# A vision tower on one core: another order of loads and products at the start, and the last four groups in an order of their own

## The chip, the cores and the metric

The kernel runs on one core of a Trainium2 chip. The metric is the device time of one execution in microseconds. TensorE (PE in the rows) multiplies matrices out of SBUF into PSUM banks, VectorE (DVE), ScalarE (ACT) and GpSimd (POOL) compute element by element, and SyncE (SP) issues most of the DMAs. Each engine runs its own list of instructions in order; semaphores tie the lists together.

## What is computed

The input `x` holds 64 pairs of images of 104 x 104 pixels. The reference has three stages:

```python
# 1. tokens: each image and its four copies shifted by 4 pixels, normed over all of it, then a conv with stride 8
concat = jnp.concatenate((x, lu, ru, ld, rd), axis=1)
normed = (concat - mean) * rsqrt(var + EPS) * gamma[None] + beta[None]
y = conv(normed, W, stride 8) + b                    # 169 tokens of 128 values, for each of 64 images
# 2. a linear attention over the tokens, with a state S (128 x 128) shared by the batch
S = S + LR * jnp.einsum('bd,be->de', vt, kt)         # token after token, the cls token first
out = jnp.einsum('de,be->bd', S, qt)
h = h + outs
# 3. h = h + ffn(layernorm(h)); the ffn adds to columns 128 to 159 alone, which 128 values don't have:
#    it returns its input, and the result is h + layernorm(h)
```

The sums over the token axis make stage 2 serial: each token's state is the state before plus one product. q, k and v come from the layer norm of h.

## The kernel before

**Tokens.** 169 tokens (13 rows of 13 patches) are computed two at a time as a tile of 128 lines (85 tiles), and four tiles make a group (22 groups, the last with one tile). The convolution of a group is 5 shifts of `conv(item)` (lines 467 to 480), each a product of the weights `wt` with `scaled`, the patches of one row of patches times gamma. `scaled` is written by `scale_shift` (391 to 397): row 0 by DVE, rows 1 to 12 by POOL (`scale`, 956), one instruction of 128 x 832 for each row and shift, in a ring of two rows; row r waits until the products that read row r-2 are over. Rows come in by `load_row` (403). Shifts 3 and 4 of a row read the offsets that came with the row before.

**Image statistics.** Mean and variance over each image are needed only afterwards: `bn_stats` of DVE over `images`, which comes in by chunks (`STAT_CHUNKS`, line 51, lines 889 to 898), then `sums` (`sums_ready`, line 919), a product that adds partitions (602), the variance (923 to 930), a power on POOL (1012), `scale_cols` on ScalarE (715), a product that makes rows of it (606), and `own_scales` on DVE (940). The effect of mean, beta and bias on a token is a small product of `terms` with `own_scales`: for the first five groups (`EARLY`) `early(g)` (494) makes it apart and DVE's `whole(g)` (726) adds it; later it is part of the group's convolution (479). `terms` is made from tables (585 to 591), parked in DRAM and read back turned (441 to 444).

**The steps.** After `early(0)` every engine walks through steps t = -8, -7, ... (`START`), four steps to a group. TensorE's step (552 to 568) holds some convolution items (`late_conv`), the transposes of a group (`turn`), `vr(t + 4)` (508; the value and the normed row of a tile, from a high and a low part of g), and once in four steps `products` (516, the state's increments of four tiles) and `read`s (535). ScalarE turns PSUM into SBUF (`high`, `rows_out`, `values_out`, `group_out`) and writes results (`finish`). DVE adds the states (`first_state`, `second_state`, 740 to 756), takes layer norm statistics, adds the outputs (`add_out`) and takes the second layer norm's moments, variance and gains (`ln2_moments`, `ln2_variance`, `ln2_affine`). POOL makes g_low (`low`), the powers (`power`, `ln2_power`) and the scaled rows. SP stores a group when it is finished (`store`).

**The end.** For the last tiles, the list of steps is bent by helper functions (`product_batch`, `read_batch`, `add_step`, `moments_step`, `affine_step`, `finish_step`): pairs of tiles are multiplied and read in turn from tile 79 on, and the last group but one is finished by DVE (949 to 952).

**The opening.** SP issues in this order: `gam` (all gammas), row 0, the first offsets, `wt`, `small`, row 1, `bet`, chunks 0 and 1 of the images, row 2, chunks 2 to 5 (423 to 434), and once DVE has scaled row 0, row 3. TensorE runs group 0, the small products (574 to 577), the tables, the cls token's `vr`, group 1, group 2, three shifts of group 3, the image sums, two shifts of group 3, the scale rows, two shifts of group 4, the cls output and `early(0)` (570 to 615).

Of the kernel before, what the change touches and what calls it, by code (L numbers as in the profile page):

```python
# [32 lines left out]

EARLY_SHIFTS = 2
# [16 lines left out]
STAT_CHUNKS = [(0, 28), (28, 24), (52, 12), (64, 16), (80, 12), (92, 12)]  # L51
# [50 lines left out]

LAST = TILES - TILES % PER_GROUP - PER_GROUP
PAIRS = [range(t, min(t + 2, TILES)) for t in range(LAST, TILES, 2)]


def product_batch(t):

    if t >= LAST - 1:
        return PAIRS[t - LAST + 1] if t - LAST + 1 < len(PAIRS) else range(0)  # L110
    return range(t, t + PER_GROUP) if t >= 0 and t % PER_GROUP == 0 else range(0)


def read_batch(t):

    if t >= LAST:
        return PAIRS[t - LAST] if t - LAST < len(PAIRS) else range(0)
    if t == LAST - 1:
        return range(LAST - PER_GROUP, LAST)
    return range(t - PER_GROUP, t) if t > 0 and t % PER_GROUP == 0 else range(0)  # L120


END = LAST + len(PAIRS)

SPARE_BANKS = PAIRS[1:2]
BATCHES = [read_batch(t) for t in range(END) if len(read_batch(t))]


def batch_of(t):

    return next(b for b, tiles in enumerate(BATCHES) if t in tiles)


def sum_step(t):

    return t - t % PER_GROUP + 1 + t % PER_GROUP // 2 if t < LAST else LAST + (t - LAST) // 2


def add_step(t):

    if t >= LAST:
        return LAST + 1 + (t - LAST) // 2
    return t - t % PER_GROUP + 2 * PER_GROUP - 1 if t < LAST - PER_GROUP else LAST

SECOND_LAST = GROUPS - 2


def moments_step(g):  # L150

    return add_step(tiles_of(g)[-1]) + 1

BACK = 4
TOGETHER = GROUPS - BACK


def affine_step(g):  # L160
    return moments_step(g) + (4 if g < TOGETHER else 1)


def finish_step(t):

    return affine_step(t // PER_GROUP) + 1 + (t % PER_GROUP if t // PER_GROUP < TOGETHER - 1 else t % PER_GROUP // 2)


EARLY_ROWS = 4

# [15 lines left out]
def tower(nc, x_rows, x_windows, first_offsets, gamma, beta, weight, smalls, cls_tok, out, parked):  # L186
    with ExitStack() as ctx:
# [11 lines left out]
        gam = sb("gam", [P, SHIFTS, PATCHES])  # L199
        bet = sb("bet", [P, SHIFTS, PATCHES])  # L200
# [5 lines left out]
        g_low = sb("g_low", [P, 2, COLS], F32R)  # L206
        values = sb("values", [P, VALUE_SLOTS, 2, E])
# [12 lines left out]
        w_mv = sb("w_mv", [P, 2, 2])  # L220
# [7 lines left out]
        powers = sb("powers", [P, 11])  # L228
# [10 lines left out]
        rstd = sb("rstd", [P, GROUPS + BACK, 2 * PER_GROUP + 1])  # L239
        ln2_stats = sb("ln2_stats", [P, TILES + 1, 6])  # L240
# [23 lines left out]
        ln1_mv = dve_ps[:, 256:256 + 2 * (TILES + 1)].rearrange("p (a b) -> p a b", b=2)  # L264
        unit = dve_ps[:, 500:500 + PER_GROUP + 1]
# [3 lines left out]
        gamma_in = sem("gamma_in")  # L269
        weight_in = sem("weight_in")  # L270
# [37 lines left out]
        scaled_rows = sem("scaled_rows")  # L308
        conv_step = sem("conv_step")
# [26 lines left out]
        second_last_ready = sem("second_last_ready")  # L336
# [15 lines left out]
        def out_bank(b):  # L352

            return turn_ps if len(BATCHES) - b in (1, 3) else out_ps

        def rho_of(t):
            return rstd[:, t // PER_GROUP, t % PER_GROUP:t % PER_GROUP + 1]

        def ln2_part(buf, g):

            return buf[:, g + BACK, PER_GROUP:PER_GROUP + len(tiles_of(g)) + (g == 0)]

        def banks_of(t):

            return (conv_ps[0], conv_ps[1]) if any(t in pair for pair in SPARE_BANKS) else (first_ps, second_ps)

# [699 lines left out]
```

## Time and profile before

| | |
|---|---|
| median of 3 runs | 230.68 us (230.67 to 231.07) |
| the profiled execution | 230.59 us, of which the span from first to last instruction is 228.8 us |
| TensorE busy, DVE, ACT, POOL | 201.1 us, 156.4 us, 111.9 us, 158.0 us |
| mean granted clock of TensorE | 0.975 |
| read and written in HBM | 19.77 MB, 5.92 MB |

The profile is one execution. Times are from the span's start, in us. An instruction's row gives its start, its length, its engine and line, and in brackets how long the engine stood idle before it and what ended that. A busy TensorE isn't one at its peak: a product that runs at the slow clock counts as busy as well. PEclk is the granted clock, 1.00 for 2.4 GHz and 0.50 for 1.2 GHz.

### The profile page before, as it was taken

How to read it: one execution, taken by the hardware profiler on the slowest of the kernel's cores; microseconds unless marked ns; L12 is line 12 of the kernel's file. 1: busy time of each engine (PE TensorE's matmuls, PEld its weight loads, DVE VectorE, ACT ScalarE, POOL GpSimd, SP SyncE). 2: the span in 40 equal slices, each digit the busy share in tenths (PEclk: the TensorE clock that was granted, in tenths of full speed). 3: DMA queues.
4: the chain of work that ended last, by engine and by line, in shares of the span. 5: the costliest groups of instructions: out<-in, count | busy, mean ns of one | idle time of the engine just before them, and what ended most of it. 6: DMA issues, size and time to landing. Idle time of an engine off the chain costs nothing.

```text
span 228.8 us, 4922 instructions
## 1 busy us (share of the span) xinstructions
PE 201.1 (88%) x1558; PEld 170.5 (75%) x1558; DVE 156.4 (68%) x765; ACT 111.9 (49%) x243; POOL 158.0 (69%) x124
## 2 busy tenths in 40 slices
PE   0299999899899999999999999999999999967720
PEld 0289898778688899888888888898888888856510
DVE  2558992351576796597778769577748967878882
ACT  6002211345334564665556576467467556665460
POOL 1039789899982999959999489489998225333340
PEclk9999999999999999999999999999999999999955
DMA  6999957913112005061062512201201220121235
GB/s 169 371 428 422 422 224 115 382 59 112 46 37 122 3 0 194 18 202 46 3 199 48 180 24 46 49 9 41 46 3 46 47 50 1 44 50 46 46 71 122
DMA packets 16543, 26.00 MB, mean 114 GB/s; under 512 B 1319, under 2 KB 13277, under 8 KB 16262
## 3 DMA queue, kind: packets, MB, share of 16 engines
q1 hardware_dynamic: 16108, 25.31, 34.5%
q10 hardware_dynamic: 410, 0.38, 0.5%
q8 instruction: 13, 0.21, 0.4%
q14 instruction: 12, 0.10, 0.1%
HBM read 19.77 MB, written 5.92 MB: 112 GB/s over the span
## 4 chain that ended last, share of the span: by engine, by line
PE 74%; POOL 9%; DMA 5%; DVE 4%; ACT 3%; issue 2%; SPq 1%; DVEq 0%; ACTq 0%; POOLq 0%
PE conv L473 36%; PE vr_ps L513 13%; PE first_ps L526 9%; PE outs L546 9%; POOL scaled L397 7%; DMA wt<-weight 3%; PE turn L505 3%; PE conv L479 2%; ACT values L649 2%; DMA out<-images 1%; POOL g_low L966 1%; PE second_ps L585 1%; PE turn L585 1%; DVE state L755 1%; DVE state L747 1%
## 5 line engine op out<-in xcount | busy, mean ns | idle before, releaser
L473 PE MATMUL conv<-scaled,wt 128*128 128x256 f32 (+3 forms) x460 | 116.8, 375 | 10.1 <-DMA wt<-weight 10.1
L397 POOL TENSOR_TENSOR scaled<-rows,gam 128x832 f32<-128x832 f32 x60 | 93.8, 1586 | 6.0 <-PE conv L473 6.0
L473 PEld LDWEIGHTS conv<-scaled,wt 128*128 128x128 f32 x460 | 77.7, 194 | 18.4 <-DMA wt<-weight 10.1
L649 ACT ACTIVATE values<-vr_ps,rstd 128x256 f32<-128x256 f32 x85 | 40.3, 475 | 70.5 <-PE vr_ps L513 59.6
L976 POOL TENSOR_TENSOR rstd<-var,powers 128x8 f32<-128x8 f32 (+2 forms) x22 | 33.7, 1530 | 31.4 <-DVE var L767 31.4
L747 DVE TENSOR_TENSOR state<-first_ps,state 128x128 f32<-128x128 f32 x83 | 24.2, 291 | 31.1 <-PE first_ps L526 25.5
L657 ACT ACTIVATE images<-images,ln_shift,ln_gain 128x128 f32<-128x128 f32 x81 | 38.3, 484 | 5.3 <-DVE ln_shift L811 3.1
L513 PE MATMUL vr_ps<-w_high,g_low 128*128 128x256 f32 x85 | 34.1, 401 | 3.8 <-ACT values L649 3.8
L966 POOL TENSOR_TENSOR g_low<-g_t,g_high 128x512 fp32r<-128x512 f32 (+1 forms) x22 | 27.2, 1236 | 6.4 <-ACT g_high L636 6.4
L736 DVE BATCH_NORM_STATS2 ln_stats<-images 128x6 f32<-128x128 f32 x85 | 23.7, 284 | 6.7 <-ACT images L643 6.5
L755 DVE TENSOR_TENSOR state<-second_ps,state 128x128 f32<-128x128 f32 x82 | 23.2, 283 | 2.5
L526 PEld LDWEIGHTS first_ps<-values 64*128 64x128 f32 x166 | 20.1, 187 | 6.3 <-issue 5.4
L546 PE MATMUL outs<-state,g_t 128*64 128x128 f32 x328 | 23.0, 281 | 1.7 <-DVE state L755 1.6
L513 PEld LDWEIGHTS vr_ps<-w_high,g_low 128*128 128x128 f32 x85 | 16.0, 188 | 11.2 <-issue 9.9
L526 PE MATMUL first_ps<-values 64*128 64x128 f32 x166 | 24.3, 285 | 0.0
L513 PE MATMUL vr_ps<-w_low,g_high 128*128 128x256 f32 x85 | 23.9, 281 | 0.0
L513 PE MATMUL vr_ps<-w_high,g_high 128*128 128x256 f32 x85 | 23.8, 280 | 0.0
L529 PE MATMUL second_ps<-values 64*128 64x128 f32 x164 | 23.8, 285 | 0.0
L776 DVE SCALAR_TENSOR_TENSOR images<-outs,rstd,images 128x128 f32<-128x128 f32 x82 | 22.9, 343 | 0.0
L629 ACT COPY g_t<-conv 128x512 f32<-128x512 f32 (+1 forms) x22 | 12.3, 561 | 20.2 <-PE conv L473 20.2
L546 PEld LDWEIGHTS outs<-state,g_t 128*64 128x64 f32 x328 | 17.6, 137 | 4.6 <-DVE state L755 2.1
L529 PEld LDWEIGHTS second_ps<-values 64*128 64x128 f32 x164 | 19.8, 187 | 0.0
(116 smaller groups left out, 219.4 us busy)
## 6 DMA issues: line engine op xcount, KB each, us to landing
rows<-x_windows SPq DMA_DIRECT2D x13, 864.0 KB, 5.7
out<-images SPq DMA_DIRECT2D x42, 128.0 KB, 2.4
images<-x_rows SPq DMA_DIRECT2D x3, 624.0 KB, 20.7
images<-x_rows SPq DMA_DIRECT2D x1, 1456.0 KB, 13.2
images<-x_rows SPq DMA_DIRECT2D x1, 1248.0 KB, 15.6
images<-x_rows SPq DMA_DIRECT2D x1, 832.0 KB, 19.7
small<-smalls SPq DMA_DIRECT2D x1, 512.0 KB, 8.7
terms<-parked SPq DMA_DIRECT2D x3, 168.0 KB
```

The costliest lines, as they stand in the source:

```text
L397: return eng.tensor_tensor(scaled[:, s, at:at + N], window, gains, ALU.mult)
L473: last = pe.matmul(conv_ps[g % 2][:, at:at + n * B], wt[:, s], scaled[:, s, a % RING:a % RING + n], start=first, stop=(g < EARLY and s == ...
L513: last = pe.matmul(vr_ps[:, 0:2 * E], x[:, g % 2, at:at + E], w[:], start=(i == 0), stop=(i == 2))
L526: first = pe.matmul(first_bank[:, at:at + E], values[0:B, slot, 0], values[0:B, slot, 1], start=True, stop=True, skip_group_check=True)
L529: second = pe.matmul(second_bank[:, at:at + E], values[B:P, slot, 0], values[B:P, slot, 1], start=True, stop=True, skip_group_check=True)
L546: last = pe.matmul(out_bank(b)[a:a + B, at:at + E], g_t[:, t // PER_GROUP % G_SLOTS, at + a:at + a + B], state[:, t % STATE_SLOTS, half], ...
L649: act.activation(values[:, t % VALUE_SLOTS].rearrange("p a e -> p (a e)"), vr_ps[:, 0:2 * E], ACT.Identity, scale=rho_of(t)).then_inc(vr_r ...
L657: last = act.activation(tile_of(result, OUT_SLOTS, t), tile_of(h2, H2_SLOTS, t), ACT.Identity, scale=gain_of(t), bias=shift_of(t))
L747: dve.tensor_tensor(state[:, t % STATE_SLOTS, 0], banks_of(t)[0][:, at:at + E], state[:, (t - 1) % STATE_SLOTS, 1], ALU.add).then_inc(stat ...
L755: dve.tensor_tensor(state[:, t % STATE_SLOTS, 1], banks_of(t)[1][:, at:at + E], state[:, t % STATE_SLOTS, 0], ALU.add).then_inc(state_read ...
L966: pool.tensor_tensor(g_low[:, g % 2, 0:cols], g_t[:, g % G_SLOTS, 0:cols], g_high[:, g % 2, 0:cols], ALU.subtract).then_inc(low_ready, 1)
L976: pool.tensor_tensor(rstd[:, g, 0:cols], var[:, g, 0:cols], powers[:, 0:cols], ALU.pow).then_inc(rho_ready, 1)
```

## The change

**Loads.** SP's order is new: row 0's own gammas (`gam_first`, 128 x 65), the left half of row 0 (the patches), `wt`, the right half of row 0, the first offsets, `gam`, `bet`, `small`, row 1, image chunks 0, 1, 2, row 2, chunks 3, 4, and, after DVE has scaled row 0, row 3 and then chunks 5 and 6. There are seven chunks for six.

**TensorE.** 14 products of zeros (fp32, 128 x 128, two instructions each) run ahead of the first real one. The tables come ahead of the small products, group 1 ahead of the cls token's `vr`, group 2 ahead of the cls state, four shifts of group 3 ahead of the image sums, and the last shift of group 3 and two of group 4 ahead of the scale rows. DVE's scaling of row 0 waits for the right half at shift 1. Some small operations go from DVE to ScalarE (`cls_t`, `center`, `wq_c`, `wk_c`), and the weights' low part is taken from PSUM.

**Two shifts by ScalarE.** Shift 4 of rows 2 and 3 is scaled by ScalarE, 13 activations of 128 x 64 each, and no longer by POOL; the power of the cls token stands behind row 1 on POOL.

**The last four groups** (tiles 72 to 84) leave the list of steps: each engine has a `tail()` in which their operations are written in order. The last two groups share one first and one second layer norm step, `vr` gets a second bank for odd tiles from 77 on, the reads of groups 19 to 21 get banks of their own, and the last stores go out by halves, one of them from ScalarE's queue.

```diff
-STAT_CHUNKS = [(0, 28), (28, 24), (52, 12), (64, 16), (80, 12), (92, 12)]
+STAT_CHUNKS = [(0, 16), (16, 16), (32, 20), (52, 16), (68, 16), (84, 8), (92, 12)]
+BY_SCALAR = ((2, 4), (3, 4))
@@ sync
-            sp.dma_start(gam[:], gamma).then_inc(gamma_in, 16)
-            load_row(0)
-            sp.dma_start(rows[:, ROW_SLOTS - 1, N:2 * N + 1], first_offsets).then_inc(first_offsets_in, 16)
-            sp.dma_start(wt[:], weight).then_inc(weight_in, 16)
-            sp.dma_start(small[:], smalls).then_inc(small_in, 16)
-            load_row(1)
+            sp.dma_start(gam_first[:], first_gamma).then_inc(first_gamma_in, 16)
+            sp.dma_start(rows[:, 0, 0:N], x_windows[:, 0, 0:N]).then_inc(row_in[0], 16)
+            sp.dma_start(wt[:], weight).then_inc(weight_in, 16)
+            sp.dma_start(rows[:, 0, N:2 * N + 1], x_windows[:, 0, N:2 * N + 1]).then_inc(first_right_in, 16)
+            sp.dma_start(rows[:, ROW_SLOTS - 1, N:2 * N + 1], first_offsets).then_inc(first_offsets_in, 16)
+            sp.dma_start(gam[:], gamma).then_inc(gamma_in, 16)
             sp.dma_start(bet[:], beta).then_inc(beta_in, 16)
+            sp.dma_start(small[:], smalls).then_inc(small_in, 16)
+            load_row(1)
             load_images(0)
             load_images(1)
+            load_images(2)
             load_row(2)
-            for i in range(2, len(STAT_CHUNKS)):
-                load_images(i)
+            load_images(3)
+            load_images(4)
             sp.wait_ge(scaled_first, SHIFTS)
             load_row(3)
+            load_images(5)
+            load_images(6)
@@ tensor
+            pe.wait_ge(zeros_ready, 1)
+            for _ in range(WARM):                      # 14
+                pe.matmul(out_ps[:, 0:E], zeros[:], zeros[:], start=True, stop=True, skip_group_check=True)
             pe.wait_ge(weight_in, 16)
             conv_shifts(0, 0, SHIFTS)
...
-            conv_shifts(2, 0, SHIFTS)
-            conv_shifts(3, 0, 3)
+            conv_shifts(3, 0, 4)
             pe.wait_ge(sums_ready, 2)
+            pe.wait_ge(w_low_ready, 1)
             pe.matmul(out_ps[:, 2 * E:2 * E + 2], small[:, SAME], sums[:], start=True,
                       stop=True).then_inc(image_sums_done, 1)
-            conv_shifts(3, 3, SHIFTS)
+            conv_shifts(3, 4, SHIFTS)
+            conv_shifts(EARLY - 1, 0, EARLY_SHIFTS)
             pe.wait_ge(scale_cols_ready, 1)
             pe.matmul(out_ps[:, 0:B], scale_cols[:], small[:, IDENT, 0:B], start=True,
                       stop=True).then_inc(scale_rows_done, 1)
-            conv_shifts(EARLY - 1, 0, EARLY_SHIFTS)
@@ tensor, the tail (TAIL = 72, g = 18)
+            def tail():
+                turn(LAST); turn(LAST + 1)
+                pe.wait_ge(state_ready, states_to(TAIL - 1))
+                products(g)
+                vr(TAIL + 4); ... ; vr(TAIL + 5); ... ; reads(g - 1)
+                vr(TAIL + 6); vr(TAIL + 7)
+                pe.wait_ge(h_ready, GROUPS)
+                products(g + 1)
+                vr(TAIL + 8); vr(TAIL + 9); ... ; reads(g)
+                vr(TAIL + 10); vr(TAIL + 11); vr(TAIL + 12)
+                products(LAST); products(LAST + 1)
+                reads(g + 1); reads(LAST); reads(LAST + 1)
@@ scalar
+            def scale_here(r, s):
...
+                for j in range(N):
+                    last = act.activation(scaled[:, s, r % 2 * N + j], rows[:, offsets, right + j], ACT.Identity,
+                                          scale=gam[:, s, r * N + j:r * N + j + 1])
+            def tail():
+                rows_out(LAST); values_out(TAIL + 4); high(LAST); rows_out(LAST + 1); values_out(TAIL + 5)
+                high(LAST + 1); values_out(TAIL + 6); values_out(TAIL + 7)
+                for t in range(TAIL - 13, TAIL - 6):
+                    finish_next(t)
+                for t in LAST_TILES:
+                    values_out(t)
+                for t in range(TAIL - 6, LAST_TILES[0]):
+                    finish_next(t)
+                ...
```

(Calls that stand on lines of their own are put on one line here.) DVE's `tail()` puts the state sums of tiles 72 to 84 first, with `add_out`, `ln2_stats_of` and the moments of groups 16 to 18 between them, one operation to a sum. Behind the last sum come: moments and variance of group 18, additions of 19, statistics, moments and variance of 19, additions of tiles 80 to 84, gains of 18, statistics of tiles 80 to 84, their moments and variance, gains of 19 and of the last five tiles, and three results.

## Rows read from the trace of the kernel before

**Rows 1.** The page, section 1: busy us of each engine (share of the span) and instructions.
```profile
PE 201.1 (88%) x1558; PEld 170.5 (75%) x1558; DVE 156.4 (68%) x765; ACT 111.9 (49%) x243; POOL 158.0 (69%) x124
```

**Rows 2.** Windows of the middle: busy us of each engine, PEclk, DMA share, GB/s.
```profile
70.00:100.00 30.00, 30.00 (x262) 25.95 (x260) 20.85 (x114) 16.12 (x36) 25.31 (x17) 1.00 0.19 57
```

**Rows 3.** Timeline of TensorE, opening: start us, us, what [idle before <-releaser].
```profile
10.12 7.37 PE L473 MATMUL conv<-scaled,wt 128*128 128x256 f32 x20 [10.12 <-DMA wt<-weight]
...
23.61 4.48 PE L473 MATMUL conv<-scaled,wt 128*128 128x256 f32 x20
...
37.75 0.43 PE L606 MATMUL outs<-small,scale_cols 128*128 128x64 f32 x2 [0.53 <-ACT scale_cols L715]
...
41.11 0.50 PE L498 MATMUL turn<-own_scales,terms 128*128 128x512 f32 x1 [0.92 <-DMA terms<-parked]
```

**Rows 4.** The chain that ended last, opening: start us, us, what.
```profile
33.65 3.12 POOL scaled L397 x2
...
43.06 1.27 POOL g_low L966
```

**Rows 5.** The same chain, last groups.
```profile
198.59 0.48 ACT values L649
...
199.21 0.60 PE vr_ps L513 x3
```

**Rows 6.** Timeline of DVE, last groups.
```profile
207.36 0.28 DVE L747 TENSOR_TENSOR state<-first_ps,state 128x128 f32<-128x128 f32 x1
...
219.23 0.28 DVE L747 TENSOR_TENSOR state<-first_ps,state 128x128 f32<-128x128 f32 x1
...
223.75 1.11 DVE L950 TENSOR_SCALAR images<-images,ln_gain,ln_shift 128x128 f32<-128x128 f32 x4 [0.21 <-DVE ln_shift L811]
```

**Rows 7.** Timeline of SP's queue, last issues.
```profile
225.53 1.28 SPq L420 DMA_DIRECT2D out<-images  x2
```

**Rows 8.** Windows of the opening, columns as in rows 2.
```profile
0.00:6.00 6.00, 0.00 (x0) 0.00 (x0) 1.23 (x9) 3.82 (x2) 0.68 (x14) 1.00 0.66 179
6.00:10.00 4.00, 0.00 (x0) 0.00 (x0) 1.72 (x2) 0.00 (x0) 0.00 (x0) 1.00 0.89 342
10.00:14.00 4.00, 3.88 (x9) 3.17 (x10) 3.96 (x11) 0.00 (x0) 0.00 (x0) 1.00 1.04 433
```

**Rows 9.** The page, section 5: groups with mean ns of one.
```profile
L397 POOL TENSOR_TENSOR scaled<-rows,gam 128x832 f32<-128x832 f32 x60 | 93.8, 1586 | 6.0 <-PE conv L473 6.0
```

**Rows 10.** Timeline of POOL, opening.
```profile
15.64 7.92 POOL L397 TENSOR_TENSOR scaled<-rows,gam 128x832 f32<-128x832 f32 x5
```

**Rows 11.** Groups of ScalarE by shape.
```profile
L657 ACT ACTIVATE images<-images,ln_shift,ln_gain 128x128 f32<-128x128 f32 x81 | 38.3, 484 | 5.3 <-DVE ln_shift L811 3.1 <-DMA out<-images 2.2
...
L643 ACT ACTIVATE images<-turn,moments 128x128 f32<-128x128 f32 x1 | 0.4, 361 | 0.0
```

**Rows 12.** Timeline of DVE, opening.
```profile
30.77 2.04 DVE L898 BATCH_NORM_STATS2 dve<-images 128x6 f32<-128x384 f32 x5 [0.16 <-DMA images<-x_rows]
...
33.87 0.22 DVE L919 TENSOR_REDUCE sums<-stat_tmp 128x1 f32<-128x60 f32 x1
35.40 0.16 DVE L923 TENSOR_SCALAR moments<-outs 128x1 f32<-128x1 f32 x1 [1.31 <-PE outs L602]
...
38.74 0.69 DVE L940 TENSOR_TENSOR own_scales<-outs,small 128x512 fp32r<-128x512 f32 x1
```

**Rows 13.** Timeline of SP's queue, opening.
```profile
13.07 0.33 SPq L406 DMA_DIRECT2D rows<-x_windows  x1
```

**Rows 14.** Instructions and DMAs of tile `rows`, first 45 us.
```profile
L406 SPq DMA_DIRECT2D rows<-x_windows x7: 327/417/678, 1.2 to 42.1; - x7
...
DMA to landing us min/median/max: 5.2/7.6/20.3
```

**Rows 15.** Windows of the last groups, columns as in rows 2.
```profile
210.00:211.00 1.00, 0.34 (x4) 0.25 (x3) 0.86 (x5) 0.83 (x2) 0.01 (x1) 1.00 0.35 82
217.00:218.00 1.00, 0.62 (x6) 0.29 (x4) 0.90 (x6) 0.67 (x2) 0.00 (x0) 0.59 0.22 49
```

More of the change, by code:

```diff
@@ L32 @@
 EARLY = 5
+WARM = 14
 EARLY_SHIFTS = 2
@@ L615, in _ @@
             early(0)
-            for t in range(START, END):
+            for t in range(START, TAIL):
                 step(t)
+            tail()
         @block.scalar
@@ L716, in _ @@
                      moments[:, 5:7].unsqueeze(1).to_broadcast([P, TERM_ROWS // 2, 2])).then_inc(scale_cols_ready, 1)
-            group_out(3)
-            for t in range(START, TILES):
+            scale_here(3, 4)
+            for t in range(START, TAIL):
                 step(t)
-            for k in range(TILES):
-                if finish_step(k) >= TILES and k // PER_GROUP != SECOND_LAST:
-                    finish(k)
+            tail()
         @block.vector
@@ L944, in _ @@
             whole(0)
[L945 removed]
+            for t in range(START, TAIL):
                 step(t)
[L947 to L952 removed]
+            tail()
         @block.gpsimd
@@ L986, in step @@
                     low(g + LEAD)
-                for k in range(GROUPS):
-                    if k >= TOGETHER and affine_step(k) - 1 == t:
-                        ln2_power(k)
                 if i == 3 and g + LEAD < GROUPS:
@@ L994, in step, with tail @@
                         scale(r, s)
+            def tail():
+                ln2_power(LAST - 4)
+                low(LAST)
+                low(LAST + 1)
+                pool.wait_ge(ln1_var_ready, LAST + 2)
+                pool.tensor_tensor(last_rstd[:], last_var[:], powers[:, 0:PER_GROUP + 1], ALU.pow).then_inc(rho_ready, 1)
+                for g in range(LAST - 3, LAST + 1):
+                    ln2_power(g)
             pool.memset(powers[:, 0:9], -0.5)
@@ L1013, in _ @@
                                            ALU.pow).then_inc(image_power_ready, 1)
-                    scale(r, s)
-            for t in range(START, affine_step(GROUPS - 1)):
+                    if (r, s) not in BY_SCALAR:
+                        scale(r, s)
+            for t in range(START, TAIL):
                 step(t)
+            tail()
 def kernel(x, cls_tok, L0_tok_gamma, L0_tok_beta, L0_tok_W, L0_tok_b, L0_attn_Wq, L0_attn_Wk, L0_attn_Wv,
```

450 lines of the change are left out of this document (297 added, 153 removed).

## The prediction

> **What bounds the kernel now.** I read the page first, then the chain of waits, then the timelines of each engine at both ends. TensorE is busy 201.1 of 228.8 us [rows 1], and in a stretch of the middle it never stops [rows 2]: from about 60 to 195 us the order of its work decides, and the change leaves that order alone. What the change can move is what lies ahead of this stretch and behind it.
>
> Ahead of it, TensorE waits 10.12 us for the weights, and its first 20 products take 7.37 us where the same 20 take 4.48 us later [rows 3]. But the chain of waits leaves TensorE at 33.5 us: it goes over POOL's scaled rows and `g_low` [rows 4], with POOL back to back until 55 us. That stretch starts with `g_low` of group 0, which needs group 0 whole, which needs `early(0)`, TensorE's product at 41.11 us [rows 3]. So the opening is worth what it does to `early(0)`, not what it does to the first product. Before, three things came together there: TensorE's own work, the image statistics, and the parked terms (the last, by 0.92 us [rows 3]).
>
> Behind the middle, the last group's chain bounds: values and products of one tile at a time (0.48 + 0.60 + about 0.14 us in turn [rows 5]), then DVE's state sums, the last at 219.23 us, and DVE's last results, to 224.86 [rows 6], SP's last issue, to 226.81 [rows 7], and the end at 228.8.
>
> **The change, opening.** Row 0's gammas (33 KB for 422.5), the left half of row 0 and the weights go first: some 0.78 MB in place of 2.1 MB. For landings I count the bytes in order of issue against what the DMA engines moved (1.07 MB by 6 us, 2.44 by 10, then 433 GB/s [rows 8]) and add 0.9 us, which is what the old weights needed beyond that (2.16 MB with the cls loads at 9.2, products from 10.12). That gives the weights at 6.2, the right half at 7.6 to 8.0, the small weights at 12.6, row 1 at 14.6, row 2 at 23.1. The first scaled shift is ready at 6.2 (left half at 5.2). The 14 zeros products (28 instructions at the slow 0.21 us) run from 1.1 to about 7, so the real ones start near 7.1 at the fast level. Shift 1 waits for the right half (about 8.0), and DVE's five scalings of 1.02 us each put group 0's end at 12.9 rather than 17.1. Then the tables (5.1 us, from 12.9, as their loads land by 12.6) and the three small products take TensorE to 18.6. Group 1 is then set by POOL: row 1 of the images lands at 14.6, five scalings of 1.58 us [rows 9, 10] end at 22.5, the group at 23.4. Group 2 runs to 28.3, the first four shifts of group 3 to 32.0 (4.3 us, and 0.86 for a shift of eight tokens, a fifth of that [rows 3]). In the old order this point of the program was reached at about 36. So TensorE gains 4 us of lead. ScalarE's 13 activations for row 2, shift 4 run from 24.5 to at most 29.2 (each between 0.2 and 0.36 us; 128 elements take 0.36 and 0.48 [rows 11]) and are covered.
>
> The lead buys nothing, for TensorE now waits for `sums_ready`. The statistics need the last chunk of the images. Before, its statistics started at 30.77, right on its landing, and ended at 34.09 [rows 12]: 3.32 us. Row 3 was issued behind all of the images, at 13.07 [rows 13], and landed 20.3 us later, at 33.4, the longest of its kind [rows 14]. The change puts row 3 (864 KB) ahead of the last two chunks, and the total ahead of the last chunk is then what it was ahead of row 3, plus 33 KB. So the last chunk lands where row 3 did: between 32.8 (30.77 plus 864 KB at 433 GB/s) and 33.5; I take 33.0, so the sums are ready at 36.3, 2.2 us later than before. TensorE stands still from 32.0 to 36.4.
>
> From there: image sums at 36.4, DVE 0.3 us later, and 2.35 us from DVE's first moment (35.40) to the scale columns' product (37.75 [rows 3, 12]), so 39.1 at most. Beside it TensorE does one shift of group 3 and two of group 4 (the two moved ones among them), 3 x 0.86 = 2.6 us, to 39.1. The scale rows' product to the end of `own_scales` took 37.75 to 39.43, 1.7 us [rows 3, 12], then the cls product, 0.3: `early(0)` at 41.2 against 41.11. ScalarE's second 13 activations (row 3, shift 4) stand ahead of `high(0)` on its queue: from 38.4 to 41.5 at best, 43.1 at worst, while `high(0)` is due at 42.5. That is 0 to 0.6 us. The parked terms leave 3 us sooner and are no longer late. Opening with a fast clock: between -0.4 and +0.8 us, I take +0.1.
>
> Now the clock. The trace shows the granted clock at 1.00 while TensorE was 0.34 busy in one microsecond and dense around it, and the fall to 0.5 at about 217.6, after some 2.5 us at 0.4 to 0.6 busy [rows 15]. No row shows 4.4 us of complete idleness. I expect it to fall to 1.2 GHz there, and the 2.6 us of products behind the wait to run partly at the slow level. The opening's slow spell lasted from 10.12 to about 15.7, so the whole 2.6 could be doubled; if the fall comes late or the rise soon, 1.2 us is lost. I take 1.7 (ends 0 and 2.6). Sum of the opening: +1.8.
>
> The Trainium skill, "TensorE: Matmul & The Clock Gate", "What's actually happening", says that idleness throttles the array and activity releases it. By that rule the zeros products help the first group only, and the lull at 32 us undoes them; without the rule the opening would cost +0.1. The trace's fall at 217.6 agrees.
>
> **The change, last four groups.** Middle steps keep their order. `tail()` starts at step 72, at 198.3. Its products of group 18 no longer stand behind `vr(76)` and start at 199.2 (199.74 before). From tile 77 `vr` has two banks, so a tile costs what TensorE or ScalarE take alone (0.45 or 0.38 us start to start) in place of 1.25 for the round [rows 5]. Laid out by hand: `vr(76)` to `vr(79)` with `reads(17)` between end at 203.1, values of 79 at 203.8, products of group 19 at 203.9 to 205.0, DVE's first state of tile 76 at 205.1, against 207.36 [rows 6]: 2.2 us. ScalarE then does seven finishes (0.41 us each, 2.9 in all) before values of tile 80, which start at 206.6; `vr(84)` is over at 209.0, products of groups 20 and 21 at 210.3; DVE's state of tile 80 starts at 210.1 and, at 0.41 us a sum with other work between, the last is at 213.6, against 219.23 [rows 6]: 5.6 us.
>
> What is late next is DVE: all that it pushed behind the states. From 213.8: moments and variance of 18 (0.5), additions of 19 (1.1), statistics and moments of 19 (1.5), five additions (1.3), two gains (0.15), five statistics (1.05), five moments and the variance (0.7), POOL's power over five (1.2), gain (0.4), three results (0.9): 222.8. Before, this last item ended at 224.86. ScalarE, with four finishes and then two from 220.4, is done at 222.9. SP issues four stores from 222.05 at 0.64 us each [rows 7] to 224.6; the other half of the last goes from ScalarE's queue at 223. Before, SP ended at 226.81 with 2.0 us to the end. Tail: 224.6 - 226.81 = -2.2, and with ScalarE's issue beside them -2.4 (ends -1.2, if ScalarE's seven finishes hold more than the values of tile 80, and -3.4, if DVE's list packs closer).
>
> The Trainium skill, "DMA: Bandwidth & Descriptors", "Issuing engines are not separate DMA queues", says that a second issuing engine saves only the sequencer's time of issuing. I count just that, 0.2 us of one issue's 0.64; the trace has no pair of last halves to show it.
>
> **Sum.** 230.59 (span 228.8 and 1.8 around it) + 1.8 - 2.4 = 229.99; the profiled run is 0.09 under the median of 230.68, so 230.0 to 230.1. I say 230.0. About 0.2%, 0.46 us, is what a measurement of this kernel can tell from no change.
>
> **Rivals.**
> A, the forecast: lull, clock falls, part of it lost; tail -2.4. Its own range 229.0 to 231.3. Chance 0.50.
> B: the clock stays up over the lull, or the last chunk lands sooner and the lull is short. Opening 0 to +0.6, time 228.2 to 228.9. For it: the clock held at 0.34 busy [rows 15]. Against: that was not idleness. Chance 0.25.
> C, slower: the image statistics carry it alone. Row 3 ahead of the last chunks puts the sums at 36.8, all 2.6 us behind them run at half clock, the second activations hold `high(0)`: +0.5 + 2.6 + 0.2 = 3.3, less 2.4: +0.9, 231.6. It decides once the opening's loss passes the tail's 2.4, that is once `early(0)` is later than 43.5. For it: the first slow spell lasted longer than these products would. Chance 0.17.
> D: the tail's order does less than it says. ScalarE's finishes and DVE's list leave 1 us of gain; +1.8 - 1.0 = +0.8, 231.5. For it: DVE and ScalarE still hold all the old work. Against: 5.6 us of earlier states leave room. Chance 0.08.
>
> Faster by over 0.2%: 0.62 of A, nearly all of B, little of C and D: 0.57. Within: 0.20. Slower: 0.23. Range 227.9 to 231.9, from B's lower end to C's with the tail's spread.
>
> **What would show it.** TensorE's first real product near 7 and group 0 out near 13; a gap of TensorE of 4 to 5 us that ends with DVE's sums at 36 to 37; granted clock at 0.5 somewhere from 34 to 41; `early(0)` (turn from own scales) near 43; the first `g_low` near 45; the steady middle of the same length; the last state sum of DVE about 13 us ahead of the end, not 9.6; DVE back to back there. I am wrong if the last chunk's statistics start before 31.5, if no idle gap stands at 32 us, if POOL's first `g_low` is ahead of 43, or if more than 14 us lie between the last state sum and the end.

## The result

| | before | after |
|---|---|---|
| median, in the same call | 230.80 us (4 runs) | 233.22 us (4 runs, 232.54 to 233.89) |
| the profiled execution, its span | 230.59, 228.8 | 232.98, 231.1 |
| mean granted clock of TensorE | 0.975 | 0.961 |

The ratio is 1.0105 [1.0077, 1.0133]: slower, where the forecast said 230.0, and outside its range. The profiled span grew by 2.3 us. The kernel before ran again beside the experiments below, and there its executions fell into two groups: 39 of 73 took 230.1 to 231.3 us, and 34 took 232.0 to 234.9 at a lower mean clock (0.955 to 0.970 against 0.974 to 0.981).

### The profile page after: what moved, and what is told of

Same layout as the page of the kernel before. It is cut to its first block, busy times and chain, and to the rows that moved or that the text cites. A ratio compares the mean times of both kernels' runs of the same rounds, so it can differ in the third digit from the quotient of the medians.

```text
span 231.1 us, 5011 instructions
## 1 busy us (share of the span) xinstructions
PE 205.2 (89%) x1586; PEld 174.8 (76%) x1586; DVE 154.1 (67%) x759; ACT 119.6 (52%) x274; POOL 154.4 (67%) x122
## 4 chain that ended last, share of the span: by engine, by line
PE 64%; DMA 13%; DVE 8%; POOL 7%; issue 4%; ACT 2%; SPq 1%; DVEq 0%; ACTq 0%; POOLq 0%
PE conv L486 28%; PE vr_ps L528 12%; DMA images<-x_rows 9%; PE first_ps L538 8%; PE outs L555 8%; POOL scaled L400 5%; PE turn L518 3%; DMA rows<-x_windows 3%; DVE scaled L400 2%; PE conv L492 2%; DVE images L869 1%; DVE state L840 1%; DVE state L848 1%; POOL g_low L1141 1%; DMA out<-images 1%
## 5 line engine op out<-in xcount | busy, mean ns | idle before, releaser
L400 POOL TENSOR_TENSOR scaled<-rows,gam 128x832 f32<-128x832 f32 x58 | 90.6, 1586 | 19.4 <-DMA rows<-x_windows 15.8
L707 ACT ACTIVATE values<-vr_ps,rstd 128x256 f32<-128x256 f32 x78 | 37.0, 475 | 65.5 <-PE vr_ps L528 55.0
L1151 POOL TENSOR_TENSOR rstd<-var,powers 128x8 f32<-128x8 f32 (+2 forms) x20 | 30.4, 1520 | 23.8 <-DVE var L860 23.8
L1141 POOL TENSOR_TENSOR g_low<-g_t,g_high 128x512 fp32r<-128x512 f32 x21 | 26.8, 1276 | 9.6 <-ACT g_high L694 8.9
L528 PE MATMUL vr_ps<-w_high,g_low 128*128 128x256 f32 x80 | 32.4, 404 | 0.4 <-ACT values L707 0.4
L829 DVE BATCH_NORM_STATS2 ln_stats<-images 128x6 f32<-128x128 f32 x85 | 23.8, 284 | 6.7 <-ACT images L701 6.6
L538 PE MATMUL first_ps<-values 64*128 64x128 f32 x160 | 23.1, 284 | 0.1
L528 PE MATMUL vr_ps<-w_low,g_high 128*128 128x256 f32 x80 | 22.5, 281 | 0.0
L528 PE MATMUL vr_ps<-w_high,g_high 128*128 128x256 f32 x80 | 22.4, 280 | 0.0
L555 PE MATMUL outs<-state,g_t 128*64 128x128 f32 x304 | 20.8, 279 | 0.2 <-DVE images L869 0.2
L874 DVE BATCH_NORM_STATS2 ln_stats<-images 128x6 f32<-128x128 f32 x85 | 18.8, 277 | 0.0
## 6 DMA issues: line engine op xcount, KB each, us to landing
images<-x_rows SPq DMA_DIRECT2D x1, 1040.0 KB, 15.7
```

What stands on the lines that cost most here:

```text
L400: return eng.tensor_tensor(scaled[:, s, at:at + N], window, gains, ALU.mult)
L528: last = pe.matmul(vr_bank(t)[:, 0:2 * E], x[:, at:at + E], w[:], start=(i == 0), stop=(i == 2))
L538: first = pe.matmul(first_bank[:, at:at + E], values[0:B, slot, 0], values[0:B, slot, 1], start=True, stop=True, skip_group_check=True)
L555: last = pe.matmul(out_bank(g)[a:a + B, at:at + E], g_t[:, g % G_SLOTS, at + a:at + a + B], state[:, t % STATE_SLOTS, half], start=True, s ...
L707: act.activation(values[:, t % VALUE_SLOTS].rearrange("p a e -> p (a e)"), vr_bank(t)[:, 0:2 * E], ACT.Identity, scale=rho_of(t)).then_inc ...
L1141: pool.tensor_tensor(low_of(g), g_t[:, g % G_SLOTS, 0:len(tiles_of(g)) * E], high_of(g), ALU.subtract).then_inc(low_ready, 1)
```

## The profile after

TensorE's timeline at the start (start us, us, what, idle before it and what ended that) answers to [rows 3]:

```profile
1.05 5.25 PE L615 MATMUL outs<-zeros 128*128 128x128 f32 x28 [1.05 <-DVE zeros L1034]
7.11 1.13 PE L486 MATMUL conv<-scaled,wt 128*128 128x256 f32 x4 [0.81 <-DMA wt<-weight]
9.25 3.94 PE L486 MATMUL conv<-scaled,wt 128*128 128x256 f32 x16 [1.01 <-DVE scaled L400]
...
28.35 3.66 PE L486 MATMUL conv<-scaled,wt 128*128 128x128 f32 x24
37.27 0.58 PE L649 MATMUL outs<-sums,small 128*128 128x2 f32 x2 [5.25 <-DVE sums L1100]
37.71 5.21 PE L486 MATMUL conv<-scaled,wt 128*128 128x128 f32 x14
...
44.40 0.49 PE L658 MATMUL outs<-state,cls_t 128*128 128x128 f32 x2 [1.31 <-DVE own_scales L1121]
44.64 0.48 PE L511 MATMUL turn<-own_scales,terms 128*128 128x512 f32 x1
```

Read it from the bottom. `early(0)` (L511) starts at 44.64, where it started at 41.11 [rows 3]: 3.53 us later, although the first real product came 3.0 us sooner. Between lies a hole of 5.25 us that ends with the image sums, and behind it 14 products for 5.21 us. The granted clock (PEclk) is the third number from the end in the windows (busy us of PE, PEld, DVE, ACT, POOL, then PEclk, DMA share, GB/s), as in [rows 8]:

```profile
34.00:35.00 1.00, 0.00 (x0) 0.00 (x0) 1.00 (x4) 0.00 (x0) 0.55 (x1) 1.00 0.04 14
35.00:36.00 1.00, 0.00 (x0) 0.00 (x0) 0.96 (x4) 0.00 (x0) 0.00 (x0) 0.85 0.02 9
36.00:42.00 6.00, 4.73 (x14) 4.29 (x15) 1.68 (x10) 2.20 (x9) 3.43 (x3) 0.50 1.08 164
42.00:43.00 1.00, 1.00 (x5) 0.75 (x4) 0.00 (x0) 1.00 (x5) 0.36 (x1) 0.74 1.02 422
```

A mean of 0.85 in a microsecond is 0.7 us at 1.00 and 0.3 at 0.50: the clock fell at about 35.7, with TensorE idle since 32.0, and by the same sum it came back at about 42.5. The 14 products behind the hole, but for the last 0.4 us of them, ran at 1.2 GHz. What made the hole is on the chain of waits (start us, us, what), which reaches POOL's `g_low` as that of before did [rows 4], but goes over a transfer and the image sums:

```profile
12.88 21.00 DMA images<-x_rows
...
33.90 0.04 DVE dve L1078
...
37.00 0.23 DVE sums L1100
...
37.27 0.60 PE outs L649 x2
...
46.57 1.27 POOL g_low L1141
```

The last chunk of the images was issued behind row 3, landed 21.0 us later at 33.9, where the last statistics of before began at 30.77 [rows 12], and moved the sums from 34.09 to 37.22. The middle is as long as before: from `early(0)` to the `turn` of group 20 (201.91) it is 157.27 us, and was 157.28, and TensorE doesn't stop in it (as in [rows 2]):

```profile
70.00:100.00 30.00, 30.00 (x256) 26.14 (x256) 21.80 (x118) 14.97 (x33) 24.28 (x18) 1.00 0.23 70
```

The last groups stand 3.5 us later for that reason alone; 3.51 is taken off in what follows. DVE's timeline there (columns as in [rows 6]):

```profile
217.16 0.29 DVE L840 TENSOR_TENSOR state<-turn,state 128x128 f32<-128x128 f32 x1
...
221.61 0.15 DVE L907 SCALAR_TENSOR_TENSOR ln_gain<-dve,rstd 128x4 f32<-128x4 f32 x1
...
225.03 0.86 DVE L1030 TENSOR_SCALAR images<-images,ln_gain,ln_shift 128x128 f32<-128x128 f32 x3
```

The last state sum starts at 213.65 of the old time, against 219.23 [rows 6] and the 213.6 forecast; the three results end at 222.4, where 222.8 was forecast and the old ones ended at 224.86. But the span gained only 1.2 us (231.1 - 3.51 = 227.6 against 228.8). ScalarE's timeline shows why, and SP's queue behind it answers to [rows 7]:

```profile
221.86 3.44 ACT L715 ACTIVATE images<-images,ln_shift,ln_gain 128x128 f32<-128x128 f32 x8 [3.01 <-DVE ln_shift L908]
226.68 0.88 ACT L715 ACTIVATE images<-images,ln_shift,ln_gain 128x128 f32<-128x128 f32 x2 [1.38 <-DMA out<-images]
227.58 0.73 ACTq L767 DMA_DIRECT2D out<-images  x1
```

```profile
223.53 3.05 SPq L421 DMA_DIRECT2D out<-images  x4
227.19 0.49 SPq L468 DMA_DIRECT2D out<-images  x1
227.79 0.59 SPq L471 DMA_DIRECT2D out<-images  x1
```

ScalarE's last two finishes stood 1.38 us for a store. `result` has three slots (`OUT_SLOTS`), so tile 84, of group 21, writes the slot of group 18, and the chain runs: gains of 18 (DVE, 221.61), its finishes (221.86), its store (223.53 + 0.60, landed 2.43 us later), then tile 84. `ln2_affine(18)` stands late on DVE's list, behind the additions of tiles 80 to 84.

The kernel before has the same chain. Its chain that ended last runs, near its end (start us, us, what):

```profile
219.09 0.15 DVE ln_gain L810
...
221.66 3.04 DMA out<-images
...
224.78 0.49 ACT images L657
```

There ScalarE's last finish stood 2.25 us for the store of the same slot; it is the 2.2 behind `DMA out<-images` in [rows 11]. So both ends hang on the gains of group 18, and these came only 1.0 us sooner (221.61 - 3.51 = 218.1 of the old time, against 219.09), while the last state sum came 5.6 us sooner.

## The experiments

The theory was: two faults, independent of each other. The order of the loads opens a hole of 5.25 us in TensorE, and the clock that falls in it costs 2.5 us more; the tail works but for one wait for a result slot. The rivals: the new opening is slow in itself (ScalarE's two shifts, the order of the products), the clock falls whatever TensorE does there, and the missing gain of the tail is DVE's list. Each run has a median of its own (the number of runs in brackets) and a ratio to the kernel before in the same call. A second yardstick is taken from the profiled span: the start of `early(0)` tells what the opening cost, and the span minus it what the rest did (before: 228.8 - 41.11 = 187.7; after: 231.1 - 44.64 = 186.5). Each span is that of one execution. The ratios take in executions of the longer group of the kernel before too, so they make a kernel look better than its median beside 230.8 does.

**The opening alone and the tail alone.** The first has the old last groups, the second the old loads and opening.

```diff
@@ open_only: the changed kernel, with the old list of steps to its end
-TAIL = PER_GROUP * (GROUPS - 4)
+LAST = TILES - TILES % PER_GROUP - PER_GROUP
@@ tail_only: the changed kernel, with the old opening
-STAT_CHUNKS = [(0, 16), (16, 16), (32, 20), (52, 16), (68, 16), (84, 8), (92, 12)]
-BY_SCALAR = ((2, 4), (3, 4))
+STAT_CHUNKS = [(0, 28), (28, 24), (52, 12), (64, 16), (80, 12), (92, 12)]
```

> The new opening with the old last groups. Theory (the opening loses 3.5 us: early(0) at 44.6 for 41.1, from the late sums and the clock's fall in the lull; the last groups win 1.2): 230.8 + 3.5 = 234.3 us, lull from 32.0 to 37.3, granted clock 0.5 from about 36 to 42. Rival (the loss sits in the last groups, and the opening's shift is made good before the end): 231.0 or less.

> The old opening with the new last groups. Theory: 230.8 - 1.2 = 229.6 us, the last state sum of DVE 13.9 us ahead of the end, and ScalarE waits about 1.4 us for a store ahead of its last two tiles. Rival (the new order of the last groups is no faster, or slower): 230.8 or more.

Measured: the opening alone 235.39 us (6), ratio 1.0174 [1.0118, 1.0230]; `early(0)` at 45.03, the rest 187.2. The tail alone 229.78 (12), ratio 0.9922 [0.9891, 0.9952]; `early(0)` at 41.08, the rest 186.9. So the two parts have opposite signs, and neither needs the other; by the second yardstick the tail is worth 0.8 us on the old opening (187.7 to 186.9) and 0.7 on the new one (187.2 to 186.5). That yardstick is good to about 0.5 us: the same old last groups gave 187.7 and 187.2, the same new ones 186.9 and 186.5. The medians say 1.0 for the tail (230.80 to 229.78). The opening alone was 1.1 us above its expectation; the profiled execution, at 234.34, was one of its two shortest, and the other four took 235.2 to 236.9 at a lower mean clock (0.950 to 0.956 against 0.961 and 0.962). The 30 executions of the four kernels with the old opening and the new last groups (the tail alone, and the three on it below) show no longer group: each kernel's lie within 0.8 us. That suggests that the longer executions of the kernel before come from a fall of the clock in the old last groups, but none of them was profiled. The tail alone shows the same wait on ScalarE:

```profile
218.37 3.44 ACT L675 ACTIVATE images<-images,ln_shift,ln_gain 128x128 f32<-128x128 f32 x8 [3.01 <-DVE ln_shift L857]
223.19 0.88 ACT L675 ACTIVATE images<-images,ln_shift,ln_gain 128x128 f32<-128x128 f32 x2 [1.39 <-DMA out<-images]
```

**The hole filled.** Products of zeros, of which nobody reads the result, stand where TensorE waited. Nothing becomes ready sooner; only the clock can differ.

```diff
@@ lull_filled, against the changed kernel
-            pe.wait_ge(sums_ready, 2)
             pe.wait_ge(w_low_ready, 1)
+            for _ in range(22):
+                pe.matmul(out_ps[:, 3 * E:4 * E], zeros[:], zeros[:], start=True, stop=True, skip_group_check=True)
+            pe.wait_ge(sums_ready, 2)
```

> The changed kernel with 22 more products of zeros (fp32, 128 x 128, into unused columns) in TensorE's lull before the image sums. Nothing else differs. Theory (2.6 us of the opening's loss are the slow clock): the clock stays at 1.00, the 18 products behind the lull take 2.7 us and not 5.2, early(0) comes at 42.1, time 233.2 - 2.6 = 230.6 us. Rival (the products behind the lull wait for ScalarE's or POOL's scaled shifts, or the activations ahead of high(0) bound): at most 0.5 us faster.

Measured: 230.48 (12), ratio 0.9952 [0.9924, 0.9981]; the changed kernel's 233.22 less 2.7. TensorE's timeline:

```profile
31.84 5.07 PE L649 MATMUL outs<-zeros 128*128 128x128 f32 x44
37.31 0.38 PE L651 MATMUL outs<-sums,small 128*128 128x2 f32 x2 [0.40 <-DVE sums L1102]
37.56 2.85 PE L486 MATMUL conv<-scaled,wt 128*128 128x128 f32 x14
...
42.12 0.47 PE L511 MATMUL turn<-own_scales,terms 128*128 128x512 f32 x1
```

The sums come when they came before (37.31 against 37.27), and the same 14 products take 2.85 us for 5.21. From the sums' product to `early(0)` it is 4.81 us at 2.4 GHz and 7.37 with the fall: the clock alone cost 2.56. In the windows the clock is 1.00 throughout. The Trainium skill, "TensorE: Matmul & The Clock Gate", "What's actually happening", has idleness as what throttles and activity as what releases; by that rule products of zeros in the hole should hold the clock, and this trace agrees.

**Row 3 behind the images.** The other half: shorten the hole by putting row 3 back where it was.

```diff
@@ row3_last, against the changed kernel
             load_images(4)
-            sp.wait_ge(scaled_first, SHIFTS)
-            load_row(3)
             load_images(5)
             load_images(6)
+            sp.wait_ge(scaled_first, SHIFTS)
+            load_row(3)
```

> The changed kernel with row 3 loaded behind all image chunks, as before the change. Theory (the last chunk's landing sets the sums): last chunk at about 31.3, sums_ready near 34.7 for 37.2, the lull 2.7 us for 5.2; the clock then may hold: early(0) 2.5 us sooner if it falls, up to 4 if it holds but not before the parked terms, which land at 41: time 229.7 to 230.7 us. Rival (POOL's row 3, landing at 33.9 for 31, then holds the chain): no gain, 233 us.

```profile
35.13 0.51 PE L650 MATMUL outs<-sums,small 128*128 128x2 f32 x2 [3.20 <-DVE sums L1101]
35.50 4.39 PE L487 MATMUL conv<-scaled,wt 128*128 128x128 f32 x14
...
41.65 0.50 PE L512 MATMUL turn<-own_scales,terms 128*128 128x512 f32 x1
```

Measured: 230.68 (12, 230.01 to 232.15), ratio 0.9994 [0.9963, 1.0025]. The sums come 2.1 us sooner, the hole is 3.20 us, and still the clock fell: 0.62 from 35 to 36, 0.50 to 38, 0.67 from 38 to 39. The way from sums to `early(0)` is 6.52 us, 1.7 more than at full clock. On `early(0)` itself this fall cost next to nothing, for with row 3 last and the clock held it waits for the parked terms until 41.58 and 41.68 (`combined` and `combined_pool`, below), and here it starts at 41.65. Both parts of the opening's loss are shown by the hole filled: 2.56 for the clock, and with the clock held `early(0)` is still 1.0 later (42.12 - 41.11), with the sums 2.2 us late.

**The zeros at the start.**

```diff
@@ filled_no_zeros, against lull_filled
-WARM = 14
+WARM = 0
```

> lull_filled without the 14 products of zeros ahead of the first real one. Theory (the sums, not TensorE, set early(0)): group 0 runs at the slow clock and ends 1 to 2 us later, the lull shrinks by as much, and the time stays at 230.5 us within 0.3. Rival (the early fast clock is worth its 2 us): 232.5 us.

```profile
7.42 6.47 PE L486 MATMUL conv<-scaled,wt 128*128 128x256 f32 x20 [7.42 <-DMA wt<-weight]
...
42.43 0.49 PE L511 MATMUL turn<-own_scales,terms 128*128 128x512 f32 x1
```

Measured: 231.03 (12), ratio 0.9985 [0.9962, 1.0007], against 230.48 with them in another call, 0.2 above what was expected. The first 20 products end at 13.9 rather than 13.2, and `early(0)` is 0.31 us later. But the image sums' product is later by as much (37.62 for 37.31) and still waited for DVE (0.19 us), and from it to `early(0)` it is 4.81 us in both: the sums bind. The zeros' worth is at most 0.5 us, and nothing on TensorE's path shows it.

**The tail's wait, by two ways.** One moves the gains of group 18 up DVE's list, the other gives `result` a fourth slot; both stand on the tail alone.

```diff
@@ tail_early (in DVE's tail, ahead of the additions of tiles 80 to 84)
+                ln2_affine(g)
@@ tail_slots4
-OUT_SLOTS = 3
+OUT_SLOTS = 4
```

> tail_only with the gains of group 18 taken right behind the statistics of group 19, ahead of nine operations of DVE. Theory (the last two finishes of ScalarE wait for a store of group 18, which waits for these gains): ScalarE's finishes of group 18 start 1.9 us sooner, the wait for the store goes, and 0.8 us are won: 229.8 - 0.8 = 229.0 us. Rival (DVE's own last results set the end): no change, 229.8.

> tail_only with four result buffers for three, so that the last group's buffer was stored one group earlier. Theory: the same wait goes by another way, ScalarE's last two finishes start at 221.8 for 223.2, 229.8 - 0.7 = 229.1 us. Rival (DVE's last results set the end): 229.8.

ScalarE's timeline with four slots:

```profile
218.40 4.21 ACT L675 ACTIVATE images<-images,ln_shift,ln_gain 128x128 f32<-128x128 f32 x10 [3.01 <-DVE ln_shift L857]
222.63 0.71 ACTq L727 DMA_DIRECT2D out<-images  x1
```

Measured: gains early 229.02 (6), ratio 0.9897 [0.9863, 0.9931]; four slots 228.85 (6), ratio 0.9888 [0.9858, 0.9917]; the tail alone had 229.78. The ten finishes now run without a stop, and the rest behind `early(0)` falls from 186.9 to 186.0 and 185.8. Since either remedy gives it, and the second doesn't touch DVE's list, the wait was for the slot, and DVE's last results didn't set the end.

**Everything together, and one repair that failed.** The next kernel also stored the parked terms from SP's queue, ahead of chunks 5 and 6, as their loads were issued at 35.02 although ScalarE had issued the stores at 21.63 (25.71 and 35.13 in the kernel before).

```diff
@@ best1, against the changed kernel (with it: OUT_SLOTS = 4, gains early, 13 zeros in the hole)
-            sp.wait_ge(scaled_first, SHIFTS)
-            load_row(3)
+            for blk in range(2):
+                sp.wait_ge(table_low_ready, blk + 1)
+                sp.dma_start(parked[...], term_parts[...]).then_inc(terms_parked, 16)
             load_images(5)
             load_images(6)
+            sp.wait_ge(scaled_first, SHIFTS)
+            load_row(3)
@@ (and the two stores taken from ScalarE's queue)
```

> The changed kernel with: the parked terms stored from SP's queue ahead of image chunks 5 and 6, row 3 behind both, 13 products of zeros in the lull, the gains of group 18 early and four result buffers. Theory: sums near 34.9, the parked terms back by 38, early(0) at 39.6 for 41.1, the last groups 2.0 us shorter than in the old kernel: 230.8 - 1.5 - 2.0 = 227.3 us. Rival (the parked terms' reading isn't sooner by another queue): early(0) at 41.1, 228.8 us.

Measured: 233.70 (10, 232.33 to 235.52), ratio 1.0092 [1.0052, 1.0132]. The expectation failed by 6 us. Windows of it and TensorE's timeline:

```profile
28.00:32.00 4.00, 4.00 (x30) 4.00 (x29) 2.96 (x7) 0.75 (x2) 2.66 (x2) 1.00 1.03 405
32.00:36.00 4.00, 2.78 (x25) 2.58 (x24) 1.69 (x5) 0.00 (x0) 0.00 (x0) 1.00 1.16 129
```

```profile
31.71 3.06 PE L652 MATMUL outs<-zeros 128*128 128x128 f32 x26
38.04 0.59 PE L654 MATMUL outs<-sums,small 128*128 128x2 f32 x2 [3.26 <-DVE sums L1101]
38.48 5.47 PE L489 MATMUL conv<-scaled,wt 128*128 128x128 f32 x14
```

The stores did land sooner: the terms' loads went out at 30.40. But there they fell among the last chunks and row 3. The DMA share stayed full while the bytes moved fell from 405 to 129 GB/s, so everything behind them was late: the sums at 37.8, row 3 at POOL at 39.21 (33.64 with row 3 last alone). `early(0)` waited on row 3: the power of the image statistics stands behind that row's scalings on POOL's list. POOL's timeline:

```profile
39.21 3.12 POOL L400 TENSOR_TENSOR scaled<-rows,gam 128x832 f32<-128x832 f32 x2 [8.55 <-DMA rows<-x_windows]
42.28 0.71 POOL L1195 TENSOR_TENSOR moments<-moments,powers 128x2 f32<-128x2 f32 x1
```

In the changed kernel that power started at 38.57. The zeros ended too early as well, and the clock fell again: the 14 products ended at about 43.7, where the scale columns came at 43.3 (43.03 + 0.23), so the fall added at most 0.5 us (an estimate) to the late row. What had looked like a fault of the order, the late loads of `terms`, had kept them out of the stream.

The two kernels after it leave the stores where they were. The second also undoes ScalarE's two shifts, so that POOL scales them.

```diff
@@ combined, against the changed kernel (row 3 as in row3_last)
+            for _ in range(14):
+                pe.matmul(out_ps[:, 3 * E:4 * E], zeros[:], zeros[:], start=True, stop=True, skip_group_check=True)
@@ DVE's tail: ln2_affine(g) ahead of the additions of tiles 80 to 84
-OUT_SLOTS = 3
+OUT_SLOTS = 4
@@ combined_pool, against combined
-BY_SCALAR = ((2, 4), (3, 4))
+BY_SCALAR = ()
```

> The changed kernel with row 3 behind all image chunks, 14 products of zeros in the lull, the gains of group 18 early and four result buffers. Theory: the clock stays up, sums near 34.9, the parked terms set early(0) at 41.1 as in the old kernel; the last groups 2.0 us shorter: 230.8 - 2.0 = 228.8 us. Rival (the new opening is worth something once its two faults are gone): 228 us or less.

> combined with shift 4 of rows 2 and 3 scaled by POOL again and not by ScalarE. Theory: POOL is done with row 3 at about 42.1 for 40.5, ahead of g_low of group 0 at 43, so nothing changes: within 0.3 us of combined. Rival (ScalarE's two shifts carry a gain of the change): 1 us slower or more.

Measured: 230.35 (12, 229.11 to 230.79), ratio 0.9936 [0.9902, 0.9969], and 230.16 (12, 229.05 to 230.89), ratio 0.9931 [0.9895, 0.9967]. The first is 1.5 us above its expectation. Between the two kernels there is nothing to tell, and their shortest executions agree too (229.11 and 229.05): no worth of ScalarE's two shifts shows. In the profiled runs `early(0)` starts at 41.58 and 41.68, in both after a wait for the parked terms: 0.5 and 0.6 us later than before the change, though the terms' loads were issued at 34.91 rather than 35.13. Why they took longer, no run shows. But the spans differ, 228.9 and 227.5. The windows of the first:

```profile
38.00:39.00 1.00, 0.37 (x3) 0.20 (x2) 0.53 (x3) 1.00 (x5) 1.00 (x2) 1.00 1.22 97
39.00:40.00 1.00, 0.33 (x2) 0.30 (x2) 0.62 (x1) 1.00 (x6) 1.00 (x1) 1.00 1.93 191
40.00:41.00 1.00, 0.16 (x2) 0.00 (x0) 0.00 (x0) 0.79 (x4) 0.50 (x1) 1.00 0.56 104
41.00:42.00 1.00, 0.42 (x2) 0.38 (x3) 0.00 (x0) 0.00 (x0) 0.00 (x0) 0.96 0.84 339
42.00:45.00 3.00, 3.00 (x10) 2.36 (x9) 0.69 (x1) 0.62 (x1) 1.45 (x2) 0.50 1.00 409
```

```profile
41.58 0.52 PE L512 MATMUL turn<-own_scales,terms 128*128 128x512 f32 x1 [1.41 <-DMA terms<-parked]
41.91 2.74 PE L487 MATMUL conv<-scaled,wt 128*128 128x256 f32 x6
```

A second hole, not a full one: four microseconds in which TensorE waits for `own_scales` and then for the terms, 0.16 to 0.42 busy. The clock fell at its end, and six products took 2.74 us where they took 1.46 in the other run:

```profile
41.68 0.50 PE L511 MATMUL turn<-own_scales,terms 128*128 128x512 f32 x1 [1.06 <-DMA terms<-parked]
42.01 1.46 PE L486 MATMUL conv<-scaled,wt 128*128 128x256 f32 x6
```

The rest behind `early(0)` is 187.3 and 185.8: 1.5 us for that fall. The difference stands ahead of group 20 already (158.9 us from `early(0)` to that group's `turn`, against 157.3). The twelve runs of each kernel lie between 229.1 and 230.9, which is about that far apart, and the mean clock goes with the time: in 16 of the 24 executions it was 0.966 to 0.973 and the time 230.0 to 230.9, in 7 it was 0.977 to 0.980 and the time 229.1 to 229.8 (the last, 229.05, had 0.973). That the fall comes in some executions of both kernels and not in others fits this, but only two were profiled.

**The tail on the old opening**, with both remedies:

```diff
@@ tail_best, against tail_only
-OUT_SLOTS = 3
+OUT_SLOTS = 4
@@ DVE's tail: ln2_affine(g) ahead of the additions of tiles 80 to 84
```

> The old opening with the new last groups, the gains of group 18 early and four result buffers. Theory: both take the same wait away, so together no more than one of them: 228.8 to 229.0 us. Rival (they add): 228.2 us.

Measured: 228.62 (6, 228.54 to 228.95), ratio 0.9875 [0.9826, 0.9925]: the fastest of all, `early(0)` at 40.96, the rest 185.8. It is 2.1 us under the 230.68 of the kernel before (whose median in this call, with 13 of 23 executions in its longer group, was 232.23) and 4.6 under the changed one. Against the repaired opening (combined with POOL's shifts, 227.5) its span of 226.8 is 0.7 shorter, all of it in `early(0)` (40.96 against 41.68).

| kernel | `early(0)` | rest of the span |
|---|---|---|
| before | 41.11 | 187.7 |
| opening alone | 45.03 | 187.2 |
| after | 44.64 | 186.5 |
| hole filled / row 3 last | 42.12 / 41.65 | 186.5 / 186.4 |
| tail alone | 41.08 | 186.9 |
| gains early / four slots | 41.19 / 41.16 | 186.0 / 185.8 |
| combined with POOL's shifts / tail on the old opening | 41.68 / 40.96 | 185.8 / 185.8 |

## Why the prediction was wrong

What bounds the opening was read rightly: it is worth what it does to `early(0)` and nothing else, and the middle is passed on as it is. The hole, its place and what ends it were forecast, as were the clock's fall and the starts of group 18's products and of the state sums of tiles 76, 80 and 84 (199.22, 205.14, 210.22 and 213.65 of the old time), within 0.12 us. The sign turned on two sizes and one overlooked wait. The range was also narrower than the terms it was made of: their upper ends (+0.8, +2.6 and -1.2) give 232.8, and it stopped at 231.9.

1. **The step "I take 33.0, so the sums are ready at 36.3".** The last chunk landed at 33.9 and the sums were there at 37.22: 0.9 us, half of it in the landing's own range (it ended at 33.5), the rest beyond. The landing of row 3 before, 33.4, was the nearest row, and the value taken lay on the cheap side of it.
2. **The step "I take 1.7 (ends 0 and 2.6)" for the clock.** It cost 2.56, the upper end: the clock was at 0.50 before the first product behind the hole started and stayed there until about 42.5, 0.4 us before the last of the 14 ended. The products behind the hole, 2.85 us at full clock, take 5.21 at half. The first slow spell, which the prediction read as 10.12 to 15.7, was longer than that and named the upper end; but the granted clock reads 1.00 in it [rows 8], so that spell is shown by the products' lengths alone. With the first step that makes +3.5 for the opening, not +1.8: 0.1 + 0.9 + 2.5.
3. **The tail, "-2.4".** States, reads and DVE's results came as forecast or earlier. The list of what is late next had DVE, ScalarE and SP, but not the slot of `result` that tile 84 needs, and "what bounds the kernel now" took DVE's last results and SP's last issue for the end, where the old kernel's own chain went over that slot too (219.09 to 224.78 above, and [rows 11]). For the last use of each ring of buffers one has to ask who frees it, and behind what that stands. The wait made ScalarE end at 224.05 of the old time rather than 222.9, and the gain 1.2, the lower end given (0.7 to 0.8 by the yardstick of `open_only` and `tail_only`, 1.0 by medians). Four slots bring the gain to 1.85; the last 0.5 was not looked for. DVE's items, which the prediction adds up to 222.8, make 222.6; they ended at 222.4.

The sum by these: +3.5 - 1.2 = +2.3, which is the profiled span's. Rival C named the mechanism and its point of decision (`early(0)` past 43.5) rightly, with 231.6 too low by the tail's 1.2 and by 0.2 in the opening; only its 0.2 for `high(0)` behind ScalarE's second activations did not come, for ScalarE stood idle 2.25 us ahead of `high(0)`. Rival B's clock that stays up did not come, at 5.25 nor at 3.20 us of idleness. The fall that [rows 15] show stood at about 217.2 by the sum used above (0.59 is 0.18 us at 1.00 and 0.82 at 0.50), not at 217.6; nothing hangs on it. None of the signs set down for a wrong forecast came: the statistics began after 31.5, the gap stood at 32, `g_low` was behind 43, and 13.9 us lay between the last state sum and the end. They tested whether the mechanism was there, and it was; a bound on `early(0)` itself would have caught the sizes.

That ScalarE's shifts and the zeros cost nothing on the path held. They were also worth little: nothing that shows for the shifts, at most 0.5 us for the zeros.

## What to carry to other kernels

A lead that an engine gains ahead of a join is worth nothing until the latest input of the join moves too, and here it was worse than nothing: TensorE idled at the full clock, and the 14 products behind the hole ran at half. When a load is moved up a full stream, the last transfer of the stream is later by its bytes; ask which join waits for that one. When a tail is reordered, follow the last turn of each ring of buffers to the store that frees it, and read the chain that ended last to its end: here it named that store before anything was changed.

## What the runs showed of the hardware

- In the changed kernel TensorE was idle from 32.0 and the granted clock fell at 35.7; in the opening alone idle from 32.4, fall at 36.7; with row 3 last idle from 31.9, fall at 35.2, when products had just begun again. In `combined` it fell at 41.9, behind 4 us at 0.16 to 0.42 busy; in `combined_pool` it stayed at 1.00 with 0.82, 0.00, 0.49 and 0.32 in the same four. It came back at 42.5, 43.6 and 38.7 in the first three, and the 14 products behind the hole took 5.21, 5.47 and 4.39 us for 2.85: the price of a fall is not one number.
- The kernels whose profiled execution has a fall in the opening spread by 1.4 to 3.2 us over their executions. So does `combined_pool` (1.8), whose profiled execution has none, and the kernel before spread by 4.1 to 4.5 in each of the three later calls. The hole filled (0.8) and the four kernels with the old opening and the new last groups (0.3 to 0.8) held still; without the zeros at the start it was 1.3.
- ScalarE's 13 activations of 128 x 64 with a scale for each partition took 3.21 us, 0.247 each, near the lower of the two bounds of the forecast (0.2 and 0.36).
- The stores of the parked terms, issued from ScalarE's queue 4 us sooner, were through no sooner (the loads that wait for them went out at 35.02 and 35.13), as long as SP's queue was full of large loads; issued from SP's queue ahead of the last chunks they were through at 30.4. The Trainium skill, "DMA: Bandwidth & Descriptors", "Queues, rings and completion order", has the engines go round the queues by packets, which by itself would let such stores pass; why they didn't, no run here shows.
